# Loads moved ahead of the scans and two buffer sets for the first layer norm, in a Mamba and feed-forward kernel

## The chip, the cores and the metric

One Trainium2 chip, all 8 cores. Each core computes one of the 8 sequences of the batch, with the same program and no exchange between cores. The time is device microseconds (us) of the slowest core.

## The reference

```python
# x: (8, 2048, 1024) float32; D_MODEL 1024, D_INNER 2048, D_STATE 16, D_CONV 4
xz = layernorm(x) @ W_in                        # 1024 -> 2 * 2048
u, z = split(xz)
u = silu(causal_depthwise_conv4(u) + conv_b)
dt_in, B, C = split(u @ W_x, [1024, 1040])
dt = softplus(dt_in @ W_dt + b_dt)
A = -exp(A_log)                                 # (2048, 16)
# for each channel i and state s, over time t:
#   h[t] = exp(dt[t, i] * A[i, s]) * h[t-1] + dt[t, i] * B[t, s] * u[t, i]
#   y[t, i] = sum over s of C[t, s] * h[t] + u[t, i]
x = x + layernorm((y * silu(z)) @ W_out)
idx = argmax(log_softmax(logits) + gumbel(u_noise))
x = x + layernorm(layernorm(x) @ W[idx] + b[idx])
```

## The kernel before

**Stages.** The 2048 time steps are worked in two halves of 1024, h = 0 and h = 1.

- P1 (`emit_p1_lt`), one call for each of 8 tiles of 128 time steps: load 128x1024 of x (float32) into `convh[:, 0:1024]`, its sum on VectorE (`reduce_sum`), its squares with an accumulated sum on ScalarE into `convh[:, 1024:2048]`, a short chain of one-column operations for mean and inverse deviation, the normalised tile in bf16 (`f_norm`), then 8 transposes on TensorE, each copied out by ScalarE.
- P2 (`emit_p2_ct`), one call for each of 32 groups of 128 channels, 4 of them in an iteration when it runs beside the scans: two groups of 8 matmuls (one for each 512 time steps). Channels of u are copied into `convh`, convolved on VectorE, put through silu and stored to DRAM (`d_xconv`); channels of z are put through silu and stored (`d_sz`). u and z channels alternate.
- P3a: the product with W_x, for half h.
- P3b (`emit_p3b`), one call for each of the 16 channel groups `it`: 16 matmuls, 8 for each 512 time steps (`lc2` = 0 and 1). For each `lc2` ScalarE computes softplus in four operations: Relu (L681), Abs (L686), Exp (L691), Ln (L697), on half tiles of the float32 buffer `bigf`; VectorE adds two of the results (L703, "the first sum" and "the second sum" here). Then VectorE multiplies dt with the loaded u tile (L709, "the product").
- P4 (`emit_p4`), one call for each `it`: for each of 16 states s an exponential on ScalarE (L726), a multiply (L732), the scan on VectorE (L739 in half 0, L753 in half 1), a multiply with C (L761), additions; at the end two operations (L798, L802) and the store of the result to `d_yg` (L806, "the store").

The exponentials write two tiles in turn, `bigf` columns 2052 to 3076 and 3076 to 4100. Softplus works in columns 1024 to 1536 (`lc2` = 0) and 1536 to 2048 (`lc2` = 1), besides others.

**Order.** In half 0 the loop over `it` emits P4(0, it), P3b(0, it+1), and then one P1 tile of half 1 (it < 8) or four P2 groups of half 1 (it >= 8). In half 1 it emits P4(1, it), P3b(1, it+1), loads of W_out (it < 8), and from it = 8 on a part of the output product. P3b starts with three loads, `emit_p3b_loads`: W_dt on the POOL queue, u (L648) and silu(z) (L653) on the SP queue. `emit_p3b_loads` of `it` = 0 stands in P3a. Each engine and queue works its instructions in the order in which they were emitted. The matmul groups of P2 and P3b share three PSUM banks (psA, psB, psE) in rotation (`next_ps`), so a group waits until the bank's contents of three groups before have been read.

**Waits.** The program keeps, for each buffer, a list of records: a range of columns, its last writer, its readers since. An operation waits for the last writers of all records that overlap what it reads, and for writers and readers of all records that overlap what it writes. Reading adds the reader to each record that overlaps. Writing drops a record only if the new range contains it whole:

```python
lst[:] = [ent for ent in lst if not (lo <= ent[0] and ent[1] <= hi)]
lst.append([lo, hi, i, set()])
```

Loads and stores of one queue are counted in groups. A group stays open until an operation is emitted that depends on one of its transfers; that closes it, and whoever waits for a transfer waits for its whole group:

```python
if d in qopen[q]:
    close_group(q)
needed[i].append(d)
```

Of the kernel before, what the change touches and what calls it, by code (L numbers as in the profile page):

```python
# [8 lines left out]
AF = mybir.ActivationFunctionType  # L9
# [7 lines left out]
NT = 16  # L17
# [171 lines left out]
def build_nc():  # L189
    nc = bass.Bass("TRN2", target_bir_lowering=False)  # L190

    dx = nc.dram_tensor("x", [L, D], F32, kind="ExternalInput").ap()
# [23 lines left out]
    kb = KB()  # L216

    with ExitStack() as es:
# [5 lines left out]
        big_b = sb("big_b", [128, 27392], BF16)  # L224
        T0, T1, T2, T3 = 0, 2052, 4132, 6180
        bigf = sb("bigf", [128, 8228], F32)
# [4 lines left out]
        sm = sb("sm", [128, 7 * 1024], BF16)  # L231
# [12 lines left out]
        convh = sb("convh", [128, 2051], F32)  # L244
# [60 lines left out]
              w=["maskrep"])  # L305
# [55 lines left out]

        LN1T = ("arena", 0, 8192)

        def emit_p1_lt(h, j):
            lt = h * 8 + j
            stage_lo = None
            def f_ldx(e, lt=lt):
                return e.dma_start(out=convh[:, 0:1024],
                                   in_=dx[lt * 128:(lt + 1) * 128, :])
            kb.op("sync", f_ldx, kind="dma", w=[("convh", 0, 1024)])  # L370
            XT = ("convh", 0, 1024)
            SQ = ("convh", 1024, 2048)
            sb0 = 112
            kb.op("vector", lambda e: e.reduce_sum(statn[:, sb0:sb0 + 1], convh[:, 0:1024],
                                                   axis=AX.X), r=[XT], w=[("statn", sb0, sb0 + 1)])
            kb.op("scalar", lambda e: e.activation(convh[:, 1024:2048], convh[:, 0:1024],
                                                   AF.Square,
                                                   accum_out=statn[:, sb0 + 1:sb0 + 2]),
                  r=[XT], w=[SQ, ("statn", sb0 + 1, sb0 + 2)])
            kb.op("vector", lambda e: e.tensor_scalar(statn[:, sb0 + 2:sb0 + 3], statn[:, sb0:sb0 + 1],  # L380
                                                      1.0 / D, None, ALU.mult),
                  r=[("statn", sb0, sb0 + 1)], w=[("statn", sb0 + 2, sb0 + 3)])
            kb.op("vector", lambda e: e.tensor_scalar(statn[:, sb0 + 3:sb0 + 4], statn[:, sb0 + 1:sb0 + 2],
                                                      1.0 / D, None, ALU.mult),
                  r=[("statn", sb0 + 1, sb0 + 2)], w=[("statn", sb0 + 3, sb0 + 4)])
            kb.op("vector", lambda e: e.tensor_mul(statn[:, sb0 + 4:sb0 + 5], statn[:, sb0 + 2:sb0 + 3],
                                                   statn[:, sb0 + 2:sb0 + 3]),
                  r=[("statn", sb0 + 2, sb0 + 3)], w=[("statn", sb0 + 4, sb0 + 5)])
            kb.op("vector", lambda e: e.tensor_sub(statn[:, sb0 + 5:sb0 + 6], statn[:, sb0 + 3:sb0 + 4],
                                                   statn[:, sb0 + 4:sb0 + 5]),  # L390
                  r=[("statn", sb0 + 3, sb0 + 5)], w=[("statn", sb0 + 5, sb0 + 6)])
            kb.op("scalar", lambda e: e.activation(statn[:, sb0 + 6:sb0 + 7], statn[:, sb0 + 5:sb0 + 6],
                                                   AF.Ln, bias=cpool[:, 0:1]),
                  r=[("statn", sb0 + 5, sb0 + 6), "cpool"], w=[("statn", sb0 + 6, sb0 + 7)])
            kb.op("scalar", lambda e: e.activation(statn[:, sb0 + 7:sb0 + 8], statn[:, sb0 + 6:sb0 + 7],
                                                   AF.Exp, scale=-0.5),
                  r=[("statn", sb0 + 6, sb0 + 7)], w=[("statn", sb0 + 7, sb0 + 8)])
            kb.op("vector", lambda e: e.tensor_scalar(statn[:, sb0 + 8:sb0 + 9],
                                                      statn[:, sb0 + 2:sb0 + 3],
                                                      statn[:, sb0 + 7:sb0 + 8], -1.0,  # L400
                                                      ALU.mult, ALU.mult),
                  r=[("statn", sb0 + 2, sb0 + 3), ("statn", sb0 + 7, sb0 + 8)],
                  w=[("statn", sb0 + 8, sb0 + 9)])
            if h == 0:
                stg_ap, STG = sm[:, 2048:3072], ("sm", 2048, 3072)
            else:
                stg_ap, STG = big_b[:, 24064:25088], ("big_b", 24064, 25088)
            def f_norm(e, stg_ap=stg_ap):
                return e.activation(stg_ap, convh[:, 0:1024], AF.Identity,  # L409
                                    bias=statn[:, sb0 + 8:sb0 + 9],  # L410
                                    scale=statn[:, sb0 + 7:sb0 + 8])
            kb.op("scalar", f_norm, r=[XT, ("statn", sb0 + 7, sb0 + 9)], w=[STG])
            for dt_ in range(8):
                bank, bk = (psT, "psT") if dt_ % 2 == 0 else (psU, "psU")
                def f_tr(e, dt_=dt_, bank=bank, stg_ap=stg_ap):
                    return e.transpose(bank[:, 0:128],  # L416
                                       stg_ap[:, dt_ * 128:dt_ * 128 + 128], identb)
                kb.op("tensor", f_tr, r=[STG, ("big_b", 27136, 27264)], w=[bk])
                def f_cp(e, j=j, dt_=dt_, bank=bank):
                    return e.copy(  # L420
                        arena[:, dt_ * 1024 + j * 128:dt_ * 1024 + j * 128 + 128],
                        bank[:, 0:128])
                kb.op("scalar", f_cp, r=[bk],
                      w=[("arena", dt_ * 1024 + j * 128, dt_ * 1024 + j * 128 + 128)])
# [214 lines left out]
        def emit_p3b_loads(half, it):  # L639
            par = it % 2  # L640
            WDL = ("big_b", WDTn + par * 1024, WDTn + (par + 1) * 1024)
            def f_lw(e, it=it, par=par):
                return e.dma_start(
                    out=big_b[:, WDTn + par * 1024:WDTn + (par + 1) * 1024],
                    in_=dw_dt[:, it].rearrange("p dt i -> p (dt i)"))
            kb.op("gpsimd", f_lw, kind="dma", w=[WDL])
            def f_lxc(e, it=it, half=half, par=par):
                return e.dma_start(out=sm[:, (2 + par) * 1024:(3 + par) * 1024],  # L648
                                   in_=d_xconv[it][:, half * HF:(half + 1) * HF])
            kb.op("sync", f_lxc, kind="dma", r=[("d_xconv", it * 2 + half, it * 2 + half + 1)],  # L650
                  w=[("sm", (2 + par) * 1024, (3 + par) * 1024)])
            def f_lsz(e, it=it, half=half, par=par):
                return e.dma_start(out=sm[:, (4 + par) * 1024:(5 + par) * 1024],  # L653
                                   in_=d_sz[it][:, half * HF:(half + 1) * HF])
            kb.op("sync", f_lsz, kind="dma", r=[("d_sz", it * 2 + half, it * 2 + half + 1)],
                  w=[("sm", (4 + par) * 1024, (5 + par) * 1024)])
# [154 lines left out]
        ct_order = []  # L811
        for k in range(16):
            ct_order += [k, 16 + k]
        for j in range(8):
            emit_p1_lt(0, j)
        kb.op("vector", lambda e: e.memset(convh[:, 0:3], 0.0), w=[("convh", 0, 3)])
        for cti in range(32):
            emit_p2_ct(0, cti, ct_order)
# [10 lines left out]
                  w=[("big_b", ct * 1056, (ct + 1) * 1056)])  # L829
        emit_p3a_half(0)  # L830
        for it in range(NT):
            emit_p4(0, it, lead_reps=(it == 0))
            if it + 1 < NT:
                emit_p3b(0, it + 1)
            if it < 8:
                emit_p1_lt(1, it)
            else:
                for cti in range((it - 8) * 4, (it - 8) * 4 + 4):
                    emit_p2_ct(1, cti, ct_order)
# [32 lines left out]

        emit_p3a_half(1)
        for it in range(NT):
            emit_p4(1, it, lead_reps=(it == 0))
            if it + 1 < NT:
                emit_p3b(1, it + 1)
            if it < 8:
                for k in (it * 2, it * 2 + 1):
                    def f_lwo(e, k=k):  # L880
                        return e.dma_start(out=big_b[:, k * 1024:(k + 1) * 1024],
                                           in_=dw_out[k * 128:(k + 1) * 128, :])
                    kb.op("gpsimd", f_lwo, kind="dma",
                          w=[("big_b", k * 1024, (k + 1) * 1024)])
            if it >= 7 and it < 15:
                emit_mix_early_loads(it - 7)
            if it >= 8:
                emit_mix_early(it - 8)
# [287 lines left out]
```

How the kernel before makes its waits and increments, by code:

```python
                def body(eng):  # L155
                    for o in eng_ops:
                        for (s, v) in o["waits"]:
                            eng.wait_ge(sems[s], v)
                        inst = o["fn"](eng)
                        if o["marked"]:
                            s, v, inc = o["token"]
                            inst.then_inc(sems[s], inc)
                    if engname == "sync":
                        for (s, v) in final_waits:
                            eng.wait_ge(sems[s], v)
```

## Time and profile before

| | |
|---|---|
| median of 3 runs | 4722.66 us (4717.08 to 4725.78) |
| profiled execution, its own time | 4712.19 us |
| its span (slowest core, core 2) | 4710.6 us |
| spans of the 8 cores | 4694.1 to 4710.6 us |
| busy share of the span | VectorE 59%, TensorE 37%, ScalarE 26%, GpSimd 4% |
| granted clock of TensorE, mean | 0.539 |

P1 of half 0 takes the first 80 us or so, P2 of half 0 goes to about 350, P3a to 655, the scans of half 0 to 2332, the remaining P2 groups and P3a of half 1 to 2625, the scans of half 1 to 4020, and the output stages the rest. A line of the timeline gives start, duration, engine, line, operation and tiles, and in brackets how long the engine sat idle before it and what released it.

### The profile page before, as it was taken

The page shows a single profiled execution, that of the slowest core. Times are in us where ns is not written, and L with a number is a line of the kernel's source. Part 1 is how long each engine was busy: PE and PEld are TensorE (multiplying, and loading weights), DVE is VectorE, ACT ScalarE, POOL GpSimd, SP SyncE. Part 2 cuts the span into 40 slices and gives each one's busy share as a digit, 9 for nine tenths or more (in the row PEclk, how much of TensorE's full clock was granted, in tenths as well). Part 3 has the DMA queues.
Part 4 walks back from the last instruction along what each step waited for, and adds up shares of the span by engine and source line. Part 5 has one row for each costly group of instructions (what it writes and reads, how often), then busy time and mean ns, then how long its engine had stood idle before and what let it go on. Part 6 is the DMA issues. An engine that isn't in the chain of part 4 may idle for free.

```text
span 4710.6 us, 21866 instructions; the slowest of 8 cores (4694.1 to 4710.6 us)
## 1 busy us (share of the span) xinstructions
PE 1738.5 (37%) x3461; PEld 349.7 (7%) x3461; DVE 2780.0 (59%) x3099; ACT 1237.5 (26%) x1742; POOL 190.4 (4%) x353
## 2 busy tenths in 40 slices
PE   3775852011002333333368420100332331265533
PEld 1221110000000000000011000000000000011100
DVE  2220037878888777777700588888888888321132
ACT  3220033322222222222200422222222322122232
POOL 0111000000000000000000000010100000000000
PEclk9996555555555555555555555555555555555555
DMA  3664000000000111111110010010000000211011
GB/s 70 120 128 71 0 3 16 13 25 16 18 11 23 27 27 29 29 27 27 36 34 0 11 34 13 14 31 13 19 27 16 25 9 9 92 36 43 31 54 36
DMA packets 72727, 148.73 MB, mean 32 GB/s; under 512 B 10286, under 2 KB 10414, under 8 KB 72470
## 3 DMA queue, kind: packets, MB, share of 16 engines
q0 software_dynamic: 35120, 67.43, 8.4%
q1 hardware_dynamic: 37478, 79.92, 4.9%
q8 instruction: 40, 0.66, 0.1%
q14 instruction: 89, 0.73, 0.1%
HBM read 153.90 MB, written 39.85 MB: 41 GB/s over the span
## 4 chain that ended last, share of the span: by engine, by line
DVE 51%; PE 22%; issue 11%; ACT 7%; DMA 6%; DVEq 1%; SPq 1%; POOL 0%; ACTq 0%; POOLq 0%
DVE big_b L753 12%; DVE big_b L739 12%; DVE big_b L761 6%; DVE sm L732 6%; DVE bigf L789 2%; DMA sm<-d_sz 2%; PE psA L612 2%; PE psE L612 2%; PE psB L446 2%; PE psB L612 2%; PE psE L446 2%; PE psA L446 2%; DVE big_b L775 2%; DVE big_b L780 2%; PE psB L1005 2%
## 5 line engine op out<-in xcount | busy, mean ns | idle before, releaser
L726 ACT ACTIVATE bigf<-bigf,pa 128x1024 f32<-128x1024 f32 x512 | 584.4, 1147 | 1637.4 <-DVE big_b L753 802.6
L739 DVE TENSOR_TENSOR_SCAN big_b<-bigf,sm 128x1024 bf16<-128x1024 f32 x256 | 586.6, 2291 | 158.8 <-ACT bigf L726 117.0
L753 DVE TENSOR_TENSOR_SCAN big_b<-bigf,hcol,sm 128x1024 bf16<-128x1024 f32 x256 | 601.9, 2351 | 64.7 <-DVE sm L732 43.3
L761 DVE TENSOR_TENSOR big_b<-big_b,big_a 128x1024 bf16<-128x1024 bf16 x512 | 351.9, 687 | 29.0 <-DVE big_b L753 1.6
L703 DVE TENSOR_TENSOR bigf<-bigf 128x512 f32<-128x512 f32 x64 | 41.3, 685 | 544.6 <-ACT bigf L697 544.6
L732 DVE TENSOR_TENSOR sm<-sm,big_a 128x1024 bf16<-128x1024 bf16 x512 | 350.6, 685 | 1.9 <-ACT big_a L565 0.2
L446 PE MATMUL psB<-arena,big_b 128*128 128x512 bf16 x344 | 168.2, 489 | 224.5 <-ACT bigf L686 106.5
L446 PE MATMUL psA<-arena,big_b 128*128 128x512 bf16 x336 | 162.3, 483 | 227.8 <-ACT bigf L686 158.7
L446 PE MATMUL psE<-arena,big_b 128*128 128x512 bf16 x344 | 170.1, 495 | 165.6 <-ACT bigf L686 107.2
L416 PE MATMUL psT<-big_b 128*128 128x128 bf16 x32 | 8.5, 264 | 593.4 <-ACT big_b L409 584.9
L672 PE MATMUL psE<-arena,big_b 128*128 128x512 bf16 x168 | 98.6, 587 | 339.2 <-ACT bigf L686 317.1
L672 PE MATMUL psB<-arena,big_b 128*128 128x512 bf16 x176 | 103.3, 587 | 281.9 <-ACT bigf L686 257.9
L672 PE MATMUL psA<-arena,big_b 128*128 128x512 bf16 x168 | 98.6, 587 | 279.1 <-ACT bigf L686 256.2
L488 DVE SCALAR_TENSOR_TENSOR convh<-convh,wcol 128x1024 f32<-128x1024 f32 x96 | 123.4, 1285 | 10.0
L478 DVE COPY tails<-convh 128x3 f32<-128x3 f32 x16 | 3.7, 233 | 211.3 <-ACT convh L456 211.3
L789 DVE TENSOR_TENSOR bigf<-bigf,big_b 128x1024 f32<-128x1024 f32 x96 | 117.6, 1225 | 10.0
L952 ACT ACTIVATE bigf<-bigf 128x1024 f32<-128x1024 f32 x48 | 50.7, 1056 | 257.2 <-DVE bigf L1094 198.0
L612 PE MATMUL psA<-big_a,big_b 128*128 128x512 bf16 x176 | 103.1, 586 | 24.8 <-PE psA L612 8.2
L612 PE MATMUL psE<-big_a,big_b 128*128 128x512 bf16 x176 | 103.1, 586 | 24.8 <-PE psE L612 7.2
L709 DVE TENSOR_TENSOR sm<-bigf,sm 128x1024 bf16<-128x1024 f32 x32 | 39.2, 1225 | 116.8 <-DMA sm<-d_sz 116.5
L1049 PE MATMUL psT<-big_b 128*128 128x128 bf16 x64 | 16.9, 264 | 242.8 <-ACT big_b L987 226.0
L856 PE MATMUL psC<-big_b,arena 128*128 128x512 bf16 x128 | 75.0, 586 | 80.8 <-ACT big_b L864 62.8
(179 smaller groups left out, 2539.9 us busy)
## 6 DMA issues: line engine op xcount, KB each, us to landing
big_b<-w_in POOLq DMA_DIRECT2D x64, 256.0 KB, 3.8
sm<-ffn_w POOLq DMA_DIRECT2D x64, 256.0 KB, 6.3
convh<-x SPq DMA_DIRECT2D x16, 512.0 KB, 3.5
big_b<-w_dt POOLq DMA_DIRECT2D x32, 256.0 KB, 4.1
sm<-d_xconv SPq DMA_DIRECT2D x32, 256.0 KB, 3.4
sm<-d_sz SPq DMA_DIRECT2D x32, 256.0 KB, 3.8
d_yg<-big_b SPq DMA_DIRECT2D x32, 256.0 KB, 2.5
bigf<-d_mix POOLq DMA_DIRECT2D x16, 512.0 KB, 3.4
```

What stands on the lines that cost most here:

```text
L446: return e.matmul(ps[:, 0:512], big_b[:, rbase + lane * 1024 + dt_ * 128:rbase + lane * 1024 + dt_ * 128 + 128], arena[:, dt_ * 1024 + lc2 ...
L488: return e.scalar_tensor_tensor(convh[:, 1027:1027 + 1024], convh[:, k:k + 1024], wcol[:, ct * 4 + k:ct * 4 + k + 1], convh[:, 1027:1027 + ...
L612: return e.matmul(ps[:, 0:512], big_b[:, ct * 1056 + dp * 128:ct * 1056 + dp * 128 + 128], big_a[:, ct * 1024 + lc2 * 512:ct * 1024 + lc2 ...
L672: return e.matmul(ps[:, 0:512], big_b[:, WDTn + par * 1024 + dp * 128:WDTn + par * 1024 + dp * 128 + 128], arena[:, base_h + dp * 1024 + l ...
L726: return e.activation(bigf[:, T1 + sp * 1024:T1 + (sp + 1) * 1024], bigf[:, DTB:DTB + 1024], AF.Exp, scale=pa[:, it * 16 + s:it * 16 + s + 1])
L732: return e.tensor_mul(sm[:, 6144:7168], sm[:, par * 1024:(par + 1) * 1024], big_a[:, s * HF:(s + 1) * HF])
L739: return e.tensor_tensor_scan(big_b[:, HLn:HLn + 1024], bigf[:, T1 + sp * 1024:T1 + (sp + 1) * 1024], sm[:, 6144:7168], 0.0, ALU.mult, ALU ...
L753: return e.tensor_tensor_scan(big_b[:, HLn:HLn + 1024], bigf[:, T1 + sp * 1024:T1 + (sp + 1) * 1024], sm[:, 6144:7168], hcol[:, ic:ic + 1] ...
L761: return e.tensor_mul(big_b[:, leaf:leaf + 1024], big_b[:, HLn:HLn + 1024], big_a[:, 16384 + s * HF:16384 + (s + 1) * HF])
L775: return e.tensor_add(big_b[:, L0n:L0n + 1024], big_b[:, L0n:L0n + 1024], big_b[:, L1n:L1n + 1024])
L780: return e.tensor_add(big_b[:, L0n:L0n + 1024], big_b[:, L2n:L2n + 1024], big_b[:, L0n:L0n + 1024])
L789: kb.op("vector", lambda e: e.tensor_add(bigf[:, T2:T2 + 1024], bigf[:, T2:T2 + 1024], big_b[:, L0n:L0n + 1024]), r=[LK[0], YA], w=[YA])
```

## The change

Four edits. First, P1 of half 0 no longer works in `convh`: tile j uses one of two sets in `bigf` (x in columns 0 or 1024, squares in columns 2048 or 3072, each 1024 wide) and one of two bf16 stages in `sm`; the statistics columns alternate in both halves. Second, the x load is a function of its own, `emit_p1_ldx`; in half 0 the load of tile j+1 is emitted ahead of the work of tile j. Third, in both scan loops `emit_p3b_loads(h, it+1)` is emitted ahead of `emit_p4(h, it)`, where it stood behind it. Fourth, in half 0 the load of the P1 tile of half 1 is emitted there too.

```diff
+        def _p1_bufs(h, j):
+            if h == 0:
+                p = j % 2
+                xt_ap = bigf[:, p * 1024:(p + 1) * 1024]
+                XT = ("bigf", p * 1024, (p + 1) * 1024)
+                sq_ap = bigf[:, 2048 + p * 1024:2048 + (p + 1) * 1024]
+                SQ = ("bigf", 2048 + p * 1024, 2048 + (p + 1) * 1024)
+                stg_ap = sm[:, 2048 + p * 1024:2048 + (p + 1) * 1024]
+                STG = ("sm", 2048 + p * 1024, 2048 + (p + 1) * 1024)
+                sb0 = 104 + p * 10
+            else:
+                xt_ap = convh[:, 0:1024]
+                XT = ("convh", 0, 1024)
+                sq_ap = convh[:, 1024:2048]
+                SQ = ("convh", 1024, 2048)
+                stg_ap = big_b[:, 24064:25088]
+                STG = ("big_b", 24064, 25088)
+                sb0 = 104 + (j % 2) * 10
+            return xt_ap, XT, sq_ap, SQ, stg_ap, STG, sb0
+
+        def emit_p1_ldx(h, j):
             lt = h * 8 + j
-            def f_ldx(e, lt=lt):
-                return e.dma_start(out=convh[:, 0:1024],
-                                   in_=dx[lt * 128:(lt + 1) * 128, :])
-            kb.op("sync", f_ldx, kind="dma", w=[("convh", 0, 1024)])
-            XT = ("convh", 0, 1024)
-            SQ = ("convh", 1024, 2048)
-            sb0 = 112
+            xt_ap, XT = _p1_bufs(h, j)[0:2]
+            def f_ldx(e, lt=lt, xt_ap=xt_ap):
+                return e.dma_start(out=xt_ap, in_=dx[lt * 128:(lt + 1) * 128, :])
+            kb.op("sync", f_ldx, kind="dma", w=[XT])
...
+        emit_p1_ldx(0, 0)
         for j in range(8):
-            emit_p1_lt(0, j)
+            if j + 1 < 8:
+                emit_p1_ldx(0, j + 1)
+            emit_p1_lt(0, j, do_load=False)
...
         for it in range(NT):
+            if it + 1 < NT:
+                emit_p3b_loads(0, it + 1)
+            if it < 8:
+                emit_p1_ldx(1, it)
             emit_p4(0, it, lead_reps=(it == 0))
             if it + 1 < NT:
-                emit_p3b(0, it + 1)
+                emit_p3b(0, it + 1, do_loads=False)
             if it < 8:
-                emit_p1_lt(1, it)
+                emit_p1_lt(1, it, do_load=False)
...
         for it in range(NT):
+            if it + 1 < NT:
+                emit_p3b_loads(1, it + 1)
             emit_p4(1, it, lead_reps=(it == 0))
             if it + 1 < NT:
-                emit_p3b(1, it + 1)
+                emit_p3b(1, it + 1, do_loads=False)
```

## Rows read from the trace of the kernel before

**Rows 1.** The page, chain that ended last: share of the span by engine.

```profile
DVE 51%; PE 22%; issue 11%; ACT 7%; DMA 6%; DVEq 1%; SPq 1%; POOL 0%; ACTq 0%; POOLq 0%
```

**Rows 2.** Busy time by stretch: stretch, its length, engines (instructions), clock, DMA share, GB/s.

```profile
2625.00:4020.00 1395.00, 313.74 (x552) 57.44 (x552) 1209.88 (x1098) 406.12 (x448) 80.66 (x153) 0.50 0.07 18
```

**Rows 3.** Idle before L709 (us, times): half 0, it 0-7 and 8-14; half 1.

```profile
  DMA sm<-d_sz: 29.3, 8
...
  DMA sm<-d_sz: 24.1, 7
...
  DMA sm<-d_sz: 63.1, 15
```

**Rows 4.** Timeline, end of an iteration of half 1, VectorE and the SP queue.

```profile
3239.72 1.29 DVE L703 TENSOR_TENSOR bigf<-bigf 128x512 f32<-128x512 f32 x2
3239.88 0.32 SPq L806 DMA_DIRECT2D d_yg<-big_b  x1
...
3240.73 0.44 SPq L653 DMA_DIRECT2D sm<-d_sz  x1
...
3245.31 1.23 DVE L709 TENSOR_TENSOR sm<-bigf,sm 128x1024 bf16<-128x1024 f32 x1 [4.30 <-DMA sm<-d_sz]
```

**Rows 5.** Who waited for whom: us in total, times, longest; and the landing of L806.

```profile
ACT convh L376 <- DVE statn L374: 117.1, 8, 15.9
...
ACT convh L376 <- DMA convh<-x: 9.6, 7, 7.2
...
DMA to landing us min/median/max: 2.0/2.5/5.4
```

**Rows 6.** Timeline, softplus: two stretches, ScalarE, TensorE and VectorE.

```profile
1738.99 0.69 ACT L686 ACTIVATE bigf<-psE,bdtcol 128x512 f32<-128x512 f32 x1
...
1739.82 1.32 PE L446 MATMUL psE<-arena,big_b 128*128 128x512 bf16 x2 [53.58 <-ACT bigf L686]
1740.49 0.72 ACT L697 ACTIVATE bigf<-bigf,cpool 128x512 f32<-128x512 f32 x1
...
2618.28 0.72 ACT L697 ACTIVATE bigf<-bigf,cpool 128x512 f32<-128x512 f32 x1
...
2619.10 0.69 DVE L703 TENSOR_TENSOR bigf<-bigf 128x512 f32<-128x512 f32 x1 [3.59 <-ACT bigf L697]
...
2619.97 1.23 DVE L709 TENSOR_TENSOR sm<-bigf,sm 128x1024 bf16<-128x1024 f32 x1 [0.17 <-DVE bigf L703]
```

**Rows 7.** Timeline, an iteration with P2 groups: VectorE and TensorE.

```profile
1745.34 0.63 PE L446 MATMUL psA<-arena,big_b 128*128 128x512 bf16 x1
...
1750.90 0.63 PE L446 MATMUL psB<-arena,big_b 128*128 128x512 bf16 x1
...
1752.02 1.28 DVE L703 TENSOR_TENSOR bigf<-bigf 128x512 f32<-128x512 f32 x2
...
1756.64 1.22 DVE L709 TENSOR_TENSOR sm<-bigf,sm 128x1024 bf16<-128x1024 f32 x1 [3.33 <-DMA sm<-d_sz]
...
1768.45 0.58 PE L446 MATMUL psA<-arena,big_b 128*128 128x512 bf16 x1 [6.23 <-ACT big_b L468]
```

**Rows 8.** Timeline inside the scans of half 1.

```profile
3207.40 2.35 DVE L753 TENSOR_TENSOR_SCAN big_b<-bigf,hcol,sm 128x1024 bf16<-128x1024 f32 x1 [0.17 <-DVE sm L732]
...
3209.90 1.15 ACT L726 ACTIVATE bigf<-bigf,pa 128x1024 f32<-128x1024 f32 x1 [3.57 <-DVE big_b L753]
...
3211.32 2.35 DVE L753 TENSOR_TENSOR_SCAN big_b<-bigf,hcol,sm 128x1024 bf16<-128x1024 f32 x1 [0.17 <-DVE sm L732]
```

**Rows 9.** Timeline at the first scan of half 0.

```profile
661.55 1.15 ACT L726 ACTIVATE bigf<-bigf,pa 128x1024 f32<-128x1024 f32 x1
...
662.87 2.29 DVE L739 TENSOR_TENSOR_SCAN big_b<-bigf,sm 128x1024 bf16<-128x1024 f32 x1 [3.46 <-ACT bigf L726]
```

**Rows 10.** DMA in 15 to 85 us, GB/s in 40 slices; transfers in 3200 to 4000 us.

```profile
GB/s 2 295 2 0 0 87 213 0 5 0 143 162 0 0 7 293 0 0 0 117 183 0 0 0 272 28 0 0 61 239 0 0 0 220 84 0 0 0 0 0
...
sm<-d_sz SPq DMA_DIRECT2D x9, 256.0 KB, 4.5
```

More of the change, by code:

```diff
@@ L362, in build_nc, with emit_p1_lt @@
         LN1T = ("arena", 0, 8192)
-        def emit_p1_lt(h, j):
-            lt = h * 8 + j
-            stage_lo = None
-            def f_ldx(e, lt=lt):
-                return e.dma_start(out=convh[:, 0:1024],
-                                   in_=dx[lt * 128:(lt + 1) * 128, :])
-            kb.op("sync", f_ldx, kind="dma", w=[("convh", 0, 1024)])
-            XT = ("convh", 0, 1024)
-            SQ = ("convh", 1024, 2048)
-            sb0 = 112
-            kb.op("vector", lambda e: e.reduce_sum(statn[:, sb0:sb0 + 1], convh[:, 0:1024],
+        def _p1_bufs(h, j):
[18 more added lines that the diff above has]
+        def emit_p1_ldx(h, j):
+            lt = h * 8 + j
+            xt_ap, XT = _p1_bufs(h, j)[0:2]
+            def f_ldx(e, lt=lt, xt_ap=xt_ap):
+                return e.dma_start(out=xt_ap, in_=dx[lt * 128:(lt + 1) * 128, :])
+            kb.op("sync", f_ldx, kind="dma", w=[XT])
+        def emit_p1_lt(h, j, do_load=True):
+            lt = h * 8 + j
+            xt_ap, XT, sq_ap, SQ, stg_ap, STG, sb0 = _p1_bufs(h, j)
+            if do_load:
+                emit_p1_ldx(h, j)
+            kb.op("vector", lambda e: e.reduce_sum(statn[:, sb0:sb0 + 1], xt_ap,
                                                    axis=AX.X), r=[XT], w=[("statn", sb0, sb0 + 1)])
-            kb.op("scalar", lambda e: e.activation(convh[:, 1024:2048], convh[:, 0:1024],
+            kb.op("scalar", lambda e: e.activation(sq_ap, xt_ap,
                                                    AF.Square,
@@ L403, in emit_p1_lt, with f_norm @@
                   w=[("statn", sb0 + 8, sb0 + 9)])
[L404 to L409, printed above, removed]
+            def f_norm(e, stg_ap=stg_ap, xt_ap=xt_ap):
+                return e.activation(stg_ap, xt_ap, AF.Identity,
                                     bias=statn[:, sb0 + 8:sb0 + 9],
```

## The prediction, on record before the changed kernel ran

> **What bounds the kernel now.** I read the chain that ended last first. VectorE holds 51% of it [rows 1], so the scans set the time. In the stretch of half 1 VectorE is busy 1209.88 of 1395 us, with TensorE at a clock of 0.50 [rows 2]. Then I asked what VectorE waits for inside the scans. Nearly all of it is one place: before the product L709, waiting for the loads of u and silu(z), 29.3 + 24.1 + 63.1 = 116.5 us in 30 waits [rows 3]. The timeline of one such place shows why [rows 4]: the loads stand behind the store on the SP queue, the store waits for the last operation of P4, and so L653 starts 1.01 us after the first sum and lands 4.5 us later. From the start of the two sums to the product it is 1.29 + 4.30 us. Over all places it is 1.29 us a place plus the idle time: 8 x 1.29 + 29.3 = 39.6 us for it 0 to 7, 7 x 1.29 + 24.1 = 33.1 for it 8 to 14, and 15 x 1.29 + 63.1 = 82.4 in half 1.
>
> **The change part by part.**
>
> *Loads ahead of P4.* The loads now start some 80 us early. They need tiles whose last reader ran one iteration before, so nothing holds the SP queue. On POOL the order of issue is the same, since P4 emits nothing there. But the product doesn't become free of SP. Its loads' group is still open when the store is emitted, so the store joins it, and the product waits for the store as well. The store is issued 0.16 us after the first sum starts [rows 4] and lands in 2.5 us at the median [rows 5], so the product could start at 2.7 us. Were this all, each place would fall from 5.2 us to 2.7.
>
> *A new wait inside softplus.* P1 of half 0 now writes x into `bigf` columns 1024 to 2048. Softplus later writes 1024 to 1536 and 1536 to 2048, and neither contains the old record, which stays to the end of the scans. VectorE's first sum reads 1024 to 1536 and becomes a reader of the old record. Abs for `lc2` = 1 writes 1536 to 2048, overlaps that record, and waits for its readers, so for the first sum. That such records make true waits is visible now: in P1 of half 1 the square L376 waits for the sum L374, 8 times, while in half 0 it waits for its load alone [rows 5]; there a record of 515 to 1027 lies across both tiles of `convh`. The first sum stands behind all of P4 on VectorE. Until now Abs ran long before it; afterwards the chain is: first sum 0.69, wake-up of ScalarE 0.15 (a scan from 3207.40 for 2.35 us, the exponential at 3209.90 [rows 8]), Abs to Ln 1.50 (1738.99 to 1740.49), Ln 0.72 and 0.10 to wake VectorE (0.82, 2618.28 to 2619.10), second sum to product 0.87 [rows 6]. That is 4.03 us; I take 4.0. The store lands at 2.7 and is hidden. So it 0 to 7 gain 39.6 - 8 x 4.0 = 7.6 us, and half 1 gains 82.4 - 15 x 4.0 = 22.4 us.
>
> *The same wait in the 7 iterations with P2 groups.* There TensorE hangs on it too. The fifth matmul group of an iteration's rotation, the first z group, needs the bank that Abs of `lc2` = 1 reads. Before, it started at 1745.34, 6.7 us ahead of the first sum at 1752.02; the fourth group after that, at 1768.45, waited 6.23 us for ScalarE and came 16.43 us after the first sum, that is 11.81 us behind the product [rows 7]. Afterwards the z group starts at 0.69 + 0.15 + 0.69 (Abs) + 0.14 (1739.68 to 1739.82 [rows 6]) = 1.67 us after the first sum, and the fourth comes three group pitches of 5.56 us (1745.34 to 1750.90) later, at 18.35 us, without a pause. Before, the mean over the 7 is 33.1/7 + 11.81 = 16.54 us. The remaining groups, the second convolution and the next P4 hang on it, so each iteration loses 1.8 us, 12.7 us in all. Bounds: if the z group doesn't hold the rest, the product does, and 4.0 + 11.81 = 15.81 us gains 5 us over the 7; if the restart of TensorE costs another half microsecond, the loss is 16 us. I take 12.7.
>
> *The exponentials lose their second buffer.* The records of the squares, 2048 to 3072 and 3072 to 4096, also stay, and both tiles of the exponentials overlap the second. Each exponential now waits for the scan just before its own, where it waited for the one before that. From a scan's end to the next scan VectorE has 1.57 us of other work in half 1 (3209.75 to 3211.32 [rows 8]), about as much in half 0. The exponential takes 0.15 + 1.15 us and wakes VectorE in 0.10 [rows 6] to 0.17 us (662.70 to 662.87 [rows 9]): 1.40 to 1.47 us. It fits with 0.10 us to spare, so I cost it at nothing; without that cover each tenth of a microsecond costs 48 us over 32 x 15 scans. The last exponential of an iteration is some 4 us later, but softplus then waits for VectorE anyway.
>
> *P1 of half 0.* Its transposes and copies now end only 0.4 us before the next load lands: (9.6 - 7.2)/6 [rows 5]. The groups pair the loads: tile 2 waits for loads 2 and 3, and load 3 waits for the end of tile 1. So the odd tiles gain 0.4 us each, 1.6 us; the first tile waits for two loads, some 1.8 us more (one load fills one slice of 1.75 us at 295 GB/s [rows 10]). I take 0, from -3 (all seven gain, no loss) to +2. The load of x for P1 of half 1 lands early as well, but it joins the same wait; nothing more.
>
> **Sum.** -7.6 - 22.4 + 12.7 + 0 = -17.3 us on the profiled execution's 4712.19, so 4694.9. Its time lies 10.5 us under the median of the runs; on the median it is 4722.66 - 17.3, about 4705 us.
>
> **The rivals.** A. *The store lands late.* For: late d_sz transfers land in 4.5 us [rows 10], and the store's maximum is 5.4 [rows 5]. Against: its median of 2.5. At 4.5 the product comes at 4.8 us, 23 places lose 0.8 us, 18 us in all, and the time is 4724. From 4.5 us on there is no gain. The Trainium skill, "DMA: Bandwidth & Descriptors" (section on where the ~2 us goes), says that a transfer's fixed cost is mostly the receipt of the last write, longest when the target is HBM, as it is for this store. The trace has the store landing sooner than the loads, 2.5 us [rows 5] against 4.5 for the late loads of silu(z) [rows 10], which speaks against a long receipt here.
>
> B. *The old records don't bind.* Then only the store's wait is left: 155.1 - 30 x 2.7 = 74 us gained, in P2 iterations as well, and 4649 us. For: no timeline of before shows such a wait in `bigf`; it follows from the program's text alone. Against: the square's 8 waits [rows 5].
>
> C. *The exponentials come into view.* Wake-ups 0.1 us longer than the spare: 48 - 17 = 31 us lost, 4754 us. For: the spare is 0.10 us, with 480 scans. Against: exponentials ran in that very slot before, for 1.15 us. It decides from 0.04 us a scan on.
>
> **How the numbers follow.** The forecast has 0.63, A 0.15, B 0.10, C 0.12. The forecast's own range, with its bounds for P2 (-5 to +16) and P1 (-3 to +2) in place of 12.7 and 0, is -38 to -12 us, 4685 to 4711. A measurement tells this kernel from no change by about 0.2%, 9.4 us. The forecast is below 4713.2 in nearly all of its range, 0.55 of 0.63; with B that is 0.65 faster. The same: 0.08 and most of A, 0.20. Slower: C and the late end of A, 0.15. The range leaves out B and C and ends with a store that lands at 5 us: 4686 to 4734.
>
> **What would show it.** In the changed profile: no idle time before the product; 30 waits of VectorE before the second sum, 2.4 us each, for Ln; Abs waiting some 5 to 6 us for the first sum, 30 times; every exponential released by the scan before its own, scans of half 1 still 3.92 us apart; in the P2 iterations the z group released by Abs and no pause of TensorE three groups later; P1 of half 0 with only every second tile waiting for its load. Scans 4.0 us apart would prove C, idle time before the product A, Abs without a wait B.

## The result

The changed kernel runs in 4696.71 us (median of 11 runs, 4686.27 to 4710.24), beside 4717.08 us (4706.89 to 4725.78) for the kernel before. The ratio is 0.9957, 95% interval 0.9943 to 0.9970: 0.43% faster, 20 us. The forecast was 17.3 us, 0.37%. The two agree only as sums, and by luck: two of the terms were wrong, by -33 and +30 us.

All cores show the same picture. From the first scan to the last the eight cores take 3348.9 to 3354.4 us before (median 3350.5) and 3327.6 to 3330.5 after (median 3328.5): 22.0 us less. The last normalisation of P1 in half 0 starts 2.1 us earlier (medians 77.7 and 75.6 us).

The chain that ended last has hardly moved against [rows 1]: VectorE 50% of the span for 51, TensorE 25 for 22. It doesn't tell where the 20 us are.

```profile
DVE 50%; PE 25%; issue 13%; ACT 6%; DMA 5%; DVEq 1%; SPq 1%; POOL 0%; ACTq 0%; POOLq 0%
```

I cut the slowest core's trace at two kinds of points: the first scan of each iteration, and the end of P4's last multiply. What lies between a first scan and that end is "the scans"; what lies between that end and the next first scan is "the gap". Sums over the iterations, in us:

| | before | after | difference | forecast |
|---|---|---|---|---|
| the scans, 32 iterations | 2566.6 | 2533.2 | -33.4 | 0 |
| gaps, half 0, it 0 to 7 | 128.6 | 120.4 | -8.2 | -7.6 |
| gaps, half 0, it 8 to 14 (with P2 groups) | 256.4 | 270.4 | +14.0 | +12.7 |
| gaps, half 1, it 0 to 7 | 60.2 | 60.9 | +0.7 | |
| gaps, half 1, it 8 to 14 | 54.3 | 60.9 | +6.6 | |
| half 1 together | 114.5 | 121.8 | +7.3 | -22.4 |

First the waits of the changed kernel: engine, line, released by; us in total, times, longest. L704 is Abs, L715 Ln, L721 the first and second sum.

```profile
ACT bigf L704 <- DVE bigf L721: 181.9, 30, 6.6
...
DVE bigf L721 <- ACT bigf L715: 616.0, 34, 274.1
```

Abs waits for VectorE's first sum in all 30 places, 6.1 us each. So the old record binds. The product now waits almost nowhere for loads: these are its idle times in it 0 to 7, in it 8 to 14 and in half 1, which answer to [rows 3].

```profile
  DVE bigf L721: 1.2, 7
...
  DMA d_yg<-big_b: 1.0, 3
...
  DMA d_yg<-big_b: 13.9, 8
```

In place of 116.5 us it waits 14.9 us for the store, all but 1 of it in half 1, and there 13.4 us in it 0 to 5. The trace has the landing of some of the stores only: two in it 0 to 7 of half 0, one in it 0 to 5 of half 1 (that of it = 2), three in the rest of half 1. In us, smallest, median, largest:

```profile
DMA to landing us min/median/max: 2.0/2.0/2.0
...
DMA to landing us min/median/max: 6.2/6.2/6.2
...
DMA to landing us min/median/max: 2.0/3.8/3.9
```

The timeline of the changed kernel at the end of it = 2 of half 1 shows the late store.

```profile
2891.50 0.53 POOL L661 DMA_DIRECT2D big_b<-w_dt  x1 [84.92 <-PE psB L690]
2892.02 1.07 POOL L908 DMA_DIRECT2D big_b<-w_out  x2
2892.59 0.69 DVE L721 TENSOR_TENSOR bigf<-bigf 128x512 f32<-128x512 f32 x1
2892.74 0.32 SPq L824 DMA_DIRECT2D d_yg<-big_b  x1
2893.16 0.38 SPq L666 DMA_DIRECT2D sm<-d_xconv  x1
2893.42 0.69 ACT L704 ACTIVATE bigf<-psE,bdtcol 128x512 f32<-128x512 f32 x1 [6.22 <-DVE bigf L721]
...
2895.75 0.69 DVE L721 TENSOR_TENSOR bigf<-bigf 128x512 f32<-128x512 f32 x1 [2.48 <-ACT bigf L715]
...
2899.09 1.23 DVE L727 TENSOR_TENSOR sm<-bigf,sm 128x1024 bf16<-128x1024 f32 x1 [2.65 <-DMA d_yg<-big_b]
```

The second sum comes 3.16 us after the first, as worked out. But POOL issues the W_dt load and two W_out loads 1.2 us ahead of the store, and the loads for the iteration after next stand right behind it. The same POOL loads in the kernel before:

```profile
2887.90 0.54 POOL L643 DMA_DIRECT2D big_b<-w_dt  x1 [84.57 <-PE psE L672]
2888.42 1.08 POOL L881 DMA_DIRECT2D big_b<-w_out  x2
...
2893.93 0.32 SPq L806 DMA_DIRECT2D d_yg<-big_b  x1
```

They were 6.0 us ahead of the store. At this place, it = 2, the three landed from 0.8 us before to 1.7 us after its issue, and it landed in 2.6 us; in the changed kernel they landed 3.5 to 7.0 us after its issue, and it took 6.2. What let them start was the first Abs (`lc2` = 0): it frees a bank, the matmul group that takes the bank is the last reader of the old W_dt tile, and W_dt's load waits for that group, with the W_out loads behind it. The last exponentials of the iteration run later now, and so the first Abs, 8.2 us ahead of the first sum where it was 13.0. In it = 0 the store is late for another reason: there these loads stand 2.8 us ahead of it in the kernel before as well, and the product comes 5.4 us after the first sum (5.0 to 5.5 in e4, e6 and e7 too). The changed kernel, same iteration:

```profile
2884.41 0.69 ACT L704 ACTIVATE bigf<-psB,bdtcol 128x512 f32<-128x512 f32 x1
...
2885.24 1.32 PE L690 MATMUL psB<-arena,big_b 128*128 128x512 bf16 x2 [71.67 <-ACT bigf L704]
```

From it = 8 of half 1 on there is another wait, before the first scan (changed kernel, end of it = 8):

```profile
3409.57 1.15 ACT L744 ACTIVATE bigf<-bigf,pa 128x1024 f32<-128x1024 f32 x1
3409.71 1.23 DVE L727 TENSOR_TENSOR sm<-bigf,sm 128x1024 bf16<-128x1024 f32 x1 [0.23 <-DMA d_yg<-big_b]
3409.72 0.32 SPq L894 DMA_DIRECT2D d_mix<-big_b  x1
3410.13 0.38 SPq L666 DMA_DIRECT2D sm<-d_xconv  x1
3410.56 0.45 SPq L671 DMA_DIRECT2D sm<-d_sz  x1
3411.04 0.69 DVE L750 TENSOR_TENSOR sm<-sm,big_a 128x1024 bf16<-128x1024 bf16 x1
3415.01 2.35 DVE L771 TENSOR_TENSOR_SCAN big_b<-bigf,hcol,sm 128x1024 bf16<-128x1024 f32 x1 [3.27 <-DMA sm<-d_sz]
```

The scan writes columns 16896 to 17920 of `big_b`, the early output tile stored by L894 is 16384 to 17408. The scan always waited for that store. Now the loads for the iteration after next are emitted before the scan, join the store's open group, and the scan waits for them too.

In the iterations with P2 groups it is as the prediction has it. The first sum, Abs and TensorE's first group of z (changed kernel):

```profile
1749.26 0.68 DVE L721 TENSOR_TENSOR bigf<-bigf 128x512 f32<-128x512 f32 x1
1750.09 0.69 ACT L704 ACTIVATE bigf<-psA,bdtcol 128x512 f32<-128x512 f32 x1 [6.27 <-DVE bigf L721]
1751.03 2.79 PE L464 MATMUL psA<-arena,big_b 128*128 128x512 bf16 x4 [3.45 <-ACT bigf L704]
```

The z group starts 1.77 us after the first sum (1.67 forecast), and in six of the seven no pause of TensorE for ScalarE follows (in it 8 one of 0.6 us); the 6.23 us of [rows 7] are gone, and the gap is 38.53 us in these six where it was 36.6 on average.

The surprise is in the scans. Two neighbours in the changed kernel, to be held against [rows 8]:

```profile
3422.72 0.69 DVE L750 TENSOR_TENSOR sm<-sm,big_a 128x1024 bf16<-128x1024 bf16 x1
...
3423.51 2.35 DVE L771 TENSOR_TENSOR_SCAN big_b<-bigf,hcol,sm 128x1024 bf16<-128x1024 f32 x1
...
3426.57 0.69 DVE L750 TENSOR_TENSOR sm<-sm,big_a 128x1024 bf16<-128x1024 bf16 x1
...
3427.36 2.35 DVE L771 TENSOR_TENSOR_SCAN big_b<-bigf,hcol,sm 128x1024 bf16<-128x1024 f32 x1
3429.82 0.69 DVE L779 TENSOR_TENSOR big_b<-big_b,big_a 128x1024 bf16<-128x1024 bf16 x1
3429.86 1.15 ACT L744 ACTIVATE bigf<-bigf,pa 128x1024 f32<-128x1024 f32 x1 [2.71 <-DVE big_b L771]
```

A scan starts 0.10 us after the multiply before it ends, not 0.17, and neighbours are 3.85 us apart instead of 3.92. The profile names no wait at the scan any more. 0.07 us over 512 scans is 36 us, against 33.4 in the table.

### The profile page after: what moved, and what is told of

Its sections match the earlier page's. It is cut to its first block, busy times and chain, and to the rows that moved or that the text cites. A ratio compares the mean times of both kernels' runs of the same rounds, so it can differ in the third digit from the quotient of the medians.

```text
span 4696.9 us, 21883 instructions; the slowest of 8 cores (4669.2 to 4696.9 us)
## 1 busy us (share of the span) xinstructions
PE 1761.4 (38%) x3461; PEld 350.5 (7%) x3461; DVE 2779.4 (59%) x3099; ACT 1241.3 (26%) x1742; POOL 187.2 (4%) x353
## 4 chain that ended last, share of the span: by engine, by line
DVE 50%; PE 25%; issue 13%; ACT 6%; DMA 5%; DVEq 1%; SPq 1%; POOL 0%; ACTq 0%; POOLq 0%
DVE big_b L771 13%; DVE big_b L757 13%; DVE big_b L779 7%; DVE sm L750 7%; PE psB L464 3%; PE psE L464 3%; PE psA L464 3%; PE psA L630 2%; PE psE L630 2%; PE psB L630 2%; DVE big_b L798 2%; DVE big_b L793 2%; PE psB L1032 2%; PE psA L1032 2%; DMA bigf<-x 1%
## 5 line engine op out<-in xcount | busy, mean ns | idle before, releaser
L721 DVE TENSOR_TENSOR bigf<-bigf 128x512 f32<-128x512 f32 x64 | 44.1, 689 | 616.0 <-ACT bigf L715 616.0
L630 PE MATMUL psB<-big_a,big_b 128*128 128x512 bf16 x160 | 93.9, 587 | 22.4
```

Of the source, the lines that this page charges most:

```text
L630: return e.matmul(ps[:, 0:512], big_b[:, ct * 1056 + dp * 128:ct * 1056 + dp * 128 + 128], big_a[:, ct * 1024 + lc2 * 512:ct * 1024 + lc2 ...
```

## The experiments

Ratios are to the kernel before, run beside each on the same chip, with 95% intervals. Numbers of scans and gaps are cut as above from the slowest core of each run's trace.

**Why do the scans start earlier?** The list of an instruction's waits is built in the order of the operations that it depends on, and the waits are emitted one by one in that order, ahead of the instruction. Before, a scan depends first on VectorE's earlier work, so it waits for VectorE and then for ScalarE. Now the old records of the squares make it depend on a ScalarE operation of P1 as well, the oldest of all: so ScalarE's wait comes first and VectorE's last. That holds for 504 of the 512 scans (7 of them have a DMA wait beside). Whether it is this order can be tried directly.

```diff
+            if o["fn"].__name__ == "f_scan":
+                final.sort(key=lambda t: t[0] == "vector")
             o["waits"] = final
```

> The kernel before, with one thing changed: where a scan waits for ScalarE and for VectorE's own multiply, the wait for VectorE stands last, as it came to stand in the changed kernel. Theory 1 (the order of the two waits makes the scans of the changed kernel start 0.06 to 0.07 us earlier): half-1 scans 3.85 us apart instead of 3.92, 504 scans, 33 us less, ratio 0.993. Theory 2 (the later exponentials or the moved loads do it): scans stay 3.92 us apart, no change.

Measured: 4686.38 us, ratio 0.9923 (0.9911 to 0.9936). The scans take 2534.4 us, 32.2 less; the gaps are 2.3 us from those of before in sum. The same operations, with the order of two waits turned round, make the kernel faster than the whole change does. The rows, kernel before with VectorE's wait last:

```profile
3104.21 0.69 DVE L734 TENSOR_TENSOR sm<-sm,big_a 128x1024 bf16<-128x1024 bf16 x1
3105.00 2.35 DVE L755 TENSOR_TENSOR_SCAN big_b<-bigf,hcol,sm 128x1024 bf16<-128x1024 f32 x1
```

The reverse, on the changed kernel, with `!= "vector"` as the key:

> The changed kernel with the scans' wait for VectorE put first again, nothing else. Theory 1: scans 3.92 us apart again, 33 us more than the changed kernel, ratio to the kernel before 1.003. Theory 2: as the changed kernel, 0.9957.

Measured: 4730.63 us, ratio 1.0023 (1.0011 to 1.0035). The scans take 2565.1 us again, the gaps are those of the changed kernel (511.5 us against 512.6 over the four groups of the table). Changed kernel, VectorE's wait first:

```profile
3123.30 2.35 DVE L773 TENSOR_TENSOR_SCAN big_b<-bigf,hcol,sm 128x1024 bf16<-128x1024 f32 x1 [0.17 <-DVE sm L752]
...
3127.23 2.35 DVE L773 TENSOR_TENSOR_SCAN big_b<-bigf,hcol,sm 128x1024 bf16<-128x1024 f32 x1 [0.17 <-DVE sm L752]
```

Both agree with theory 1. All else that the change does costs 0.23% together.

**The two halves of the change alone.** P1's buffers only, with the loads of the scan loops behind P4 as before:

```diff
         for it in range(NT):
-            if it + 1 < NT:
-                emit_p3b_loads(0, it + 1)
-            if it < 8:
-                emit_p1_ldx(1, it)
             emit_p4(0, it, lead_reps=(it == 0))
             if it + 1 < NT:
-                emit_p3b(0, it + 1, do_loads=False)
+                emit_p3b(0, it + 1)
             if it < 8:
-                emit_p1_lt(1, it, do_load=False)
+                emit_p1_lt(1, it)
```

and the same in half 1.

> Only the first half of the change: P1 of half 0 in bigf, two buffers, its loads one tile ahead; the loads of the scan loops stay behind P4. Theory 1 with the old records in bigf: 33 to 35 us less from the order of the waits, 12 to 14 us more in the 7 iterations with P2 groups, 2 us less in P1, the product still waits for its loads: about 22 us less, ratio 0.995. If the moved loads shorten the scans: about 12 us more, 1.0025.

Measured: 4720.96 us, ratio 0.9994 (0.9984 to 1.0005). The interval leaves out both expected values. The scans gain 33.9 us, but the gaps lose 20.9 in it 8 to 14 of half 0 (12 to 14 expected) and 16.9 in it 0 to 7 of half 1 (none expected): there the product comes 6.0 to 9.7 us after the first sum and waits for the loads behind the store. The W_dt and W_out loads of POOL stand 1.2 us ahead of the store here too. That was missed in this expectation; e7 below takes it up.

The P2 iterations lose 7 us more than in the changed kernel. One of them, in this run:

```profile
1749.92 0.68 DVE L721 TENSOR_TENSOR bigf<-bigf 128x512 f32<-128x512 f32 x1
...
1756.15 1.23 DVE L727 TENSOR_TENSOR sm<-bigf,sm 128x1024 bf16<-128x1024 f32 x1 [2.38 <-DMA sm<-d_sz]
...
1765.07 0.32 SPq L532 DMA_DIRECT2D d_xconv<-big_b  x1
...
1768.91 0.60 ACT L486 ACTIVATE big_b<-psA 128x512 bf16<-128x512 f32 x1 [3.91 <-DMA d_xconv<-big_b]
1769.65 0.59 PE L464 MATMUL psA<-arena,big_b 128*128 128x512 bf16 x1 [1.13 <-ACT big_b L486]
```

The product comes late, 6.2 us after the first sum, and with it the convolution and its store: 15.2 us after the first sum, where it is 13.0 in the changed kernel. ScalarE's silu of z waits for that store, and TensorE's third group after z for ScalarE, 0.4 to 1.2 us in each of the seven, 6.2 us together (0.6 in the changed kernel).

The loads only, with P1 as it was:

```diff
             if h == 0:
-                p = j % 2
-                xt_ap = bigf[:, p * 1024:(p + 1) * 1024]
-                XT = ("bigf", p * 1024, (p + 1) * 1024)
...
+                xt_ap = convh[:, 0:1024]
+                XT = ("convh", 0, 1024)
...
-        emit_p1_ldx(0, 0)
         for j in range(8):
-            if j + 1 < 8:
-                emit_p1_ldx(0, j + 1)
-            emit_p1_lt(0, j, do_load=False)
+            emit_p1_lt(0, j)
```

> Only the other half: the loads of the scan loops ahead of P4, P1 of half 0 as before, in convh, one buffer. No old records in bigf: Abs does not wait for the first sum, scans 3.92 us apart. The product waits for the store: in it 0 to 7 about 2.7 us less each (22 us), in it 8 to 14 about 0.8 us less each (6 us), in half 1 the store lands late behind the loads issued right after it and the first scan waits for loads, 7 us more. Theory 1: about 21 us less, 0.9955. If the moved loads shorten the scans: 55 us less, 0.988.

Measured: 4638.69 us, ratio 0.9826 (0.9811 to 0.9840), four times the gain that was expected. The scans stay at 2564.6 us, which speaks for theory 1 on the order. The gaps fall by 23.0, 16.2, 20.3 and 15.1 us in the four groups of the table. My expectation took the store's landing of the changed kernel for a property of the moved loads. It isn't: without the old records the same store, with the same loads right behind it, lands in 2.0 us (it = 2 of half 1). The end of an iteration of half 1, loads moved only:

```profile
2858.73 0.53 POOL L660 DMA_DIRECT2D big_b<-w_dt  x1 [82.08 <-PE psE L689]
...
2864.61 1.29 DVE L720 TENSOR_TENSOR bigf<-bigf 128x512 f32<-128x512 f32 x2
2864.76 0.32 SPq L823 DMA_DIRECT2D d_yg<-big_b  x1
...
2866.85 1.23 DVE L726 TENSOR_TENSOR sm<-bigf,sm 128x1024 bf16<-128x1024 f32 x1 [0.96 <-DMA d_yg<-big_b]
```

Both sums run at once, Abs having long been done, and the product comes 2.24 us after the first. The loads alone shorten the gaps by 74.6 us; with the buffers of P1, in the changed kernel, the gaps are 13.1 us longer than before. So the buffers of P1, which gain 2 us there, cost all of that.

**The group of the early output tile.** In the changed kernel, a call that closes the open group of the SP queue before the next loads are emitted:

```diff
             if it + 1 < NT:
+                if it >= 9:
+                    kb.close("dma_s")
                 emit_p3b_loads(1, it + 1)
```

> The changed kernel; in half 1 from it = 9 on the group that holds the store of the early output tile is closed before the next loads are emitted, so that the first scan of an iteration, which writes over that tile, waits for the store alone. Theory 1 (the loads that joined this group hold the first scan): in it 8 to 14 the first scan comes 6.1 us after P4's last operation instead of 6.5 to 9.7, 18 us less in all, ratio 0.992. Theory 2 (the store itself holds it): no change, 0.9957.

Measured: 4678.99 us, ratio 0.9907 (0.9891 to 0.9923). The gaps of it 8 to 14 of half 1 fall from 60.9 to 45.4 us, 6.2 to 7.2 each, and the scan's release is the store alone:

```profile
3405.24 2.35 DVE L779 TENSOR_TENSOR_SCAN big_b<-bigf,hcol,sm 128x1024 bf16<-128x1024 f32 x1 [0.18 <-DMA d_mix<-big_b]
```

**The exponentials' second buffer.** The squares of P1 move by 4 columns onto the exponentials' own ranges, so that their records are dropped there:

```diff
-                sq_ap = bigf[:, 2048 + p * 1024:2048 + (p + 1) * 1024]
-                SQ = ("bigf", 2048 + p * 1024, 2048 + (p + 1) * 1024)
+                sq_ap = bigf[:, 2052 + p * 1024:2052 + (p + 1) * 1024]
+                SQ = ("bigf", 2052 + p * 1024, 2052 + (p + 1) * 1024)
```

and the scans' wait for VectorE is sorted last as in the first experiment.

> The changed kernel with the squares of P1 moved by 4 columns onto the very ranges of the exponentials' tiles, so that their old records are dropped and each exponential waits for the scan before last again; the old record under Abs stays; the scans' wait for VectorE is kept last. Theory 1 (the lost buffer started softplus and with it the W_dt and W_out loads some 5 us later, just ahead of the store, which then landed after 6.2 us): in half 1 the W_dt load is issued some 6 us before the store again, the store lands within 4 us, the first scan of it 1 to 4 comes at 6.1 us instead of 8.6, 11 us less, ratio 0.9935. Theory 2 (the lost buffer costs nothing, as predicted): 0.9957.

Measured: 4682.25 us, ratio 0.9913 (0.9898 to 0.9928). The gaps of it 0 to 7 in half 1 fall from 60.9 to 50.0 us, to 6.07 each from the second on but for one. The rows, two buffers again, and the one landing of a store that the trace has in it 0 to 5 of half 1 (it = 2):

```profile
2878.18 0.53 POOL L663 DMA_DIRECT2D big_b<-w_dt  x1 [82.42 <-PE psB L692]
...
2884.07 0.32 SPq L826 DMA_DIRECT2D d_yg<-big_b  x1
...
DMA to landing us min/median/max: 2.0/2.0/2.0
```

The W_dt load is 5.9 us ahead of the store again, and the store lands in 2.0 us where it took 6.2, with the same two loads of SP right behind it. The other gaps stay as in the changed kernel, within 2.5 us a group. The ratio is lower than expected (0.9935 lies outside the interval) and lower than the 13.4 us of the gaps explain, which would give 0.9929; the interval of the changed kernel's own ratio leaves room for it.

**Adding up.** The loads alone and the order of the waits together, the edits of e4 and of e1:

> Only the loads of the scan loops moved, P1 of half 0 as before, and the scans' wait for VectorE put last. Theory 1 (the two gains are independent): 0.9826 of the loads alone less 0.0077 of the order alone, ratio 0.975, 4603 us. Theory 2 (they share time): 0.978 or more.

Measured: 4613.14 us, ratio 0.9769 (0.9749 to 0.9788). The interval holds both theories' values. The trace decides it: the scans take 2532.2 us as with the order alone, and the gaps 424.4 us against 424.9 with the loads alone. The gains are independent.

Then with the groups mended, the store of P4 in a group of its own too:

```diff
+            kb.close("dma_s")
             kb.op("sync", f_spyg, kind="dma", r=[("big_b", YGn, YGn + 1024)],
```

> As e6, with the group of the loads closed before P4's store is emitted, so that the product waits for its loads alone, and the early output tile's store in a group of its own as in e5. Theory 1: the product comes 1.3 us after the first sum in all 30 places instead of 2.2 to 5 (23 us less), the first scan of it 8 to 14 of half 1 comes at 3.5 us (14 us less): 0.975 less 0.008, ratio 0.967, 4565 us. Theory 2 (something else is next behind the store): 0.972 or more.

Measured: 4573.26 us, ratio 0.9685 (0.9668 to 0.9702). The edits are those of e6 and e5 with this one. The product comes 1.39 to 1.46 us after the first sum in all 30 places, the gaps of it 8 to 14 in half 1 are 3.5 us but one of 4.6.

Last, P1's two sets of buffers put back, on ranges that later writes contain whole:

```diff
-                xt_ap = convh[:, 0:1024]
-                XT = ("convh", 0, 1024)
+                p = j % 2
+                q0 = 4132 if p == 0 else 0
+                xt_ap = bigf[:, 2052 + p * 1024:2052 + (p + 1) * 1024]
+                XT = ("bigf", 2052 + p * 1024, 2052 + (p + 1) * 1024)
+                sq_ap = bigf[:, q0:q0 + 1024]
+                SQ = ("bigf", q0, q0 + 1024)
```

> As e8, but P1 of half 0 works in bigf with two sets of buffers and loads one tile ahead, placed on the very ranges that softplus, the exponentials and P4's sum write later, so that no old record stays. Theory 1 (P1's two sets are worth what the changed kernel shows, its last normalisation 2 to 3 us earlier, and their only harm was in the records): e8 less 2 us, ratio 0.968. Theory 2 (they harm otherwise): above 0.9705.

Measured: 4569.97 us, ratio 0.9678 (0.9664 to 0.9693), 3.2% faster than before. Set against e8, P1's last normalisation starts 1.9 us earlier (medians of the cores, 75.9 and 77.8), and from the first scan to the last it takes 2.0 us longer (3207.5 and 3205.5); why isn't shown. Where the sets leave no records they do no harm that the time shows, and no good either.

## Why the prediction was right, and where it was wrong

The time and the sign were right, the time by luck. Of the steps:

- *The wait inside softplus*: right in mechanism and size. The first sum is followed by the product in 4.0 us (4.0 forecast), and it 0 to 7 of half 0 gain 8.2 us (7.6).
- *The P2 iterations*: right, +14.0 us (12.7). TensorE's pause of 6 to 7 us before the third group after z is gone, but for 0.6 us in it 8.
- *P1 of half 0*: forecast 0, measured 2.1 us gained, within its bounds. The first square comes 1.4 us later (1.8 forecast), but from there to the last normalisation it takes 56.2 us for 59.9 (medians of the cores), 3.6 less where 1.6 was forecast. The odd tiles gained more than the 0.4 us of idle time: their square starts 3.1 us after the normalisation before it ends, where it was 3.5 to 3.9 (slowest core of each), and their own normalisation follows the square's start after 2.9 us, not 3.1, as their sum on VectorE is done beforehand.
- *The exponentials' lost buffer costs nothing*: wrong. It did cost nothing inside the scans, as worked out. But "the last exponential of an iteration is some 4 us later, but softplus then waits for VectorE anyway" overlooked the first Abs, which releases a bank, hence a matmul group, hence POOL's W_dt and W_out loads. They came out beside the store, and in it = 2 it landed after 6.2 us in place of 2.0; in it 1 to 4 the product came 6.5 to 6.8 us after the first sum, where e7 has 4.0 to 4.5. e7 gives 10.9 us of it back.
- *Half 1 gains 22.4 us*: wrong; it lost 7.3. The step that failed is "The store lands at 2.7 and is hidden" in the first iterations, and in the last seven the question that wasn't asked: which other wait is on a group that the moved loads now join. I asked it for the product, not for the first scan. Of the miss of 29.7 us, e7 shows 10.9 in it 0 to 7 and e5 15.5 in it 8 to 14; 3.3 us are left.
- *The scans*: forecast unchanged, "scans of half 1 still 3.92 us apart". They are 3.85. The program's text had it: the same old records that I read for what is waited for also change in which order. e1 and e2 show -0.77% and about +0.66%.

So 33.4 us of gain not seen and 29.7 us not seen in the other direction left a sum 3 us off. That is luck. Without the turned order the change would have been slower by 0.23%. Rival A, the late store, held in 6 places of half 1, it 0 to 5, not in all; in it 1 to 4 the cause is the POOL loads beside it, which the prediction has at nothing. (Its price for A takes 4.8 us at the product, where 0.16 + 4.5 gives 4.7; that is 2 us of its 18.) Rival B didn't hold: Abs waits in all 30 places. Rival C didn't: no scans are 4.0 us apart.

The Trainium skill, "DMA: Bandwidth & Descriptors", the part on where the ~2 us goes (in the section on the anatomy of one DMA), puts most of a transfer's fixed cost of about 2 us down to the receipt of the last write; that section is on transfers that GpSimd issues, and this store is issued by SP. Here, in it = 2 of half 1, the store took 2.0 us from issue to landing when POOL's three loads stood 5.9 us or more ahead (e4, e7), and 6.2 us when they stood 1.2 us ahead. The two loads of SP stood right behind it in both. So what made it late was the POOL loads beside it; whether they drew out the transfer or the receipt, no run separates.

## What to carry to other kernels

When a planner derives waits from ranges, a new use of a buffer must be checked against every later range that overlaps it without containing it: list what each later instruction waits for, and in which order, before and after. When transfers move, ask of every open group which other instruction waits on it. And an operation that gets later off the critical path still moves the transfers behind it; look where they land.

## What the runs showed of the hardware

An instruction of VectorE that waits for ScalarE and for VectorE's own last result starts 0.10 us after that result when its own engine's wait stands last, and 0.17 us after when it stands first and the other, long satisfied, behind it. 504 such instructions are 32 us here (e1 beside before, e2 beside the changed kernel, e6 beside e4). The Trainium skill, "Perfetto Trace Analysis" (section "Identifying Dependency Chains"), says that an instruction with waits on several engines can have instructions put ahead of it that carry the additional waits. That fits: with the late condition first, a step still lies between it and the scan. No run here shows that step itself.
